# First stage of a spectral convolution with whitening: the height transform taken from whole channels by accumulating 64-row matmuls instead of from sums and differences of halves

**Trace summary.** How to read it: one execution, slowest core, us unless ns; L and a number is a source line. 1 busy time by engine, 2 the same in 40 slices (tenths; PEclk the granted TensorE clock), 3 DMA queues, 4 the chain that set the end, 5 groups by cost and what they waited for, 6 DMA issues and landing times.

```text
span 3666.7 us, 208270 instructions
## 1 busy us (share of the span) xinstructions
PE 3063.6 (84%) x84741; PEld 2066.9 (56%) x84741; DVE 2587.4 (71%) x4935; ACT 1637.8 (45%) x3624; POOL 1400.6 (38%) x1690
## 2 busy tenths in 40 slices
PE   4888888888888643256669999999999999999999
PEld 2555555555555433122247777776777777677776
DVE  3988899898888833755556666666666666666666
ACT  1433344333333322100046666666666666666665
POOL 2666666666656511445412222222222222222222
PEclk7999999999999855589989999999999999999999
DMA  9999999999999767189858889888888888888888
GB/s 207 299 296 294 300 301 302 292 299 296 295 287 287 211 84 94 13 283 355 278 187 299 299 299 300 298 299 299 300 298 299 300 299 299 298 301 297 300 299 289
DMA packets 761471, 1002.03 MB, mean 273 GB/s; under 512 B 103728, under 2 KB 464320, under 8 KB 761408
## 3 DMA queue, kind: packets, MB, share of 16 engines
q1 hardware_dynamic: 733760, 917.19, 81.0%
q10 hardware_dynamic: 27648, 83.90, 9.3%
HBM read 639.66 MB, written 361.28 MB: 273 GB/s over the span
## 4 chain that ended last, share of the span: by engine, by line
PE 63%; DVE 14%; issue 12%; DMA 5%; ACT 2%; POOL 2%; SPq 1%; DVEq 1%; POOLq 0%; ACTq 0%; another core or an unknown queue 0%
PE bank L634 15%; PE bank L614 15%; PE bank L604 12%; PE bank L618 7%; DVE reg L881 4%; DMA reg<-gram_d 4%; PE bank L444 4%; PE bank L455 4%; DVE reg L874 3%; DVE gmask L897 3%; PE bank L463 2%; PE bank L541 2%; PE bank L479 1%; ACT xh L670 1%; SPq L310 1%
## 5 line engine op out<-in xcount | busy, mean ns | idle before, releaser
L788 POOL TENSOR_TENSOR reg<-reg 128x512 f32<-128x512 f32 x512 | 752.5, 1471 | 499.1 <-PE bank L455 412.8
L670 ACT ACTIVATE xt_sb<-bank 128x512 f32<-128x512 f32 x1024 | 612.2, 598 | 700.0 <-PE bank L618 661.4
L1107 DVE SCALAR_TENSOR_TENSOR o_sb<-bank,m,mwhit 128x256 f32<-128x256 f32 x2048 | 846.6, 476 | 1.7 <-PE bank L634 1.7
L841 POOL TENSOR_TENSOR wp<-wr,tab 128x256 f32<-128x256 f32 x512 | 326.3, 637 | 1359.4 <-PE bank L634 1353.1
L1098 DVE SCALAR_TENSOR_TENSOR v_r<-v_h,tab,bank 102x512 fp32r<-102x512 f32 x512 | 382.8, 748 | 610.7 <-ACT v_h L670 610.7
L634 PEld LDWEIGHTS bank<-wp,xt_sb 64*64 64x64 f32 x32768 | 524.8, 134 | 398.6 <-issue 398.5
L881 DVE TENSOR_TENSOR reg<-xh 128x128 f32<-128x128 f32 x1024 | 592.3, 617 | 144.2 <-ACT xh L670 130.8
L614 PE MATMUL bank<-tab,reg 128*128 128x128 f32 x4096 | 644.2, 279 | 22.5 <-issue 21.9
L634 PE MATMUL bank<-wp,xt_sb 64*64 64x64 f32 x32768 | 595.1, 221 | 0.8 <-DVE o_sb L1107 0.8
L614 PEld LDWEIGHTS bank<-tab,reg 128*128 128x128 f32 x4096 | 470.3, 140 | 101.8 <-issue 40.9
L604 PE MATMUL bank<-tab,cs 128*102 128x512 f32 x1024 | 525.4, 594 | 1.9 <-DVE ey_r L1090 1.9
(11 more groups left out here) (124 smaller groups left out, 2261.5 us busy)
## 6 DMA issues: line engine op xcount, KB each, us to landing
reg<-in_x_dram SPq DMA_DIRECT2D x256, 1024.0 KB, 8.5
reg<-in_x_dram SPq DMA_DIRECT2D x512, 512.0 KB, 3.9
out_dram<-o_sb SPq DMA_DIRECT2D x512, 512.0 KB, 3.0
xh_d<-xh ACTq DMA_DIRECT2D x128, 512.0 KB
reg<-xh_d SPq DMA_DIRECT2D x128, 512.0 KB, 5.9
gram_d<-gram ACTq DMA_DIRECT2D x64, 256.0 KB
reg<-gram_d SPq DMA_DIRECT2D x64, 256.0 KB, 4.8
spec_d<-psu SPq DMA_DIRECT2D x512, 8.5 KB
```

The costliest lines, as they stand in the source:

```text
L670: copy = lambda o, i, **k: nc.scalar.activation(o, i, ACT.Copy, **k)
L788: nc.gpsimd.tensor_tensor(out=halves[:, q % 2, 1], in0=x_in[:, 2 * q:2 * q + 2, 0], in1=x_in[:, 2 * q:2 * q + 2, 1], op=ALU.subtract).then ...
L1107: ins = v.scalar_tensor_tensor(out=by_rows(o_sb[:, q, 2 * c:2 * c + 2])[:, rows], in0=bank[4 + 2 * c + rows][:, 0:W].rearrange("p (g w) -> ...
```

**Old kernel.**

| | us |
|---|---|
| runs | 3651.3, 3667.38, 3667.76 |
| median of three | 3667.38 |
| span of the profiled execution | 3666.7 |

**Task.**

```python
x = x + conv(gn(x))      # rfft2; modes kx < 32, ky < 17 only; complex 16x16 mix per head and mode; irfft2; + bias
x = x + whiten(gn(x))    # covariance of groups of 16 columns over all rows, Cholesky, whitening of each row
```

**Patch.** The height transform is taken from x itself: two matmuls a channel, one for the even rows and one for the odd rows of the height, accumulate into 64 rows of the bank (all cosines and sines of the channel). Each partition now holds two neighbouring rows of the image, so that a piece of a load is 2 KB where it was 1 KB. xh is transposed as it is, without sums over the width; the width transform accumulates over the two halves of the width, 16 + 16 modes, four pairs to a bank, and its transposes back are two a unit where they were four. The mode ky = 0 comes from the sums that ScalarE forms while it copies xh. The sums and differences on DVE and GpSimd and their buffers are gone. Rows of the tables, and of the stores and loads of spectra, are ordered anew to match.

```diff
-    par, chan, trig, i = np.unravel_index(np.arange(P), (2, 2, 2, NI))
+    chan, par, trig, i = np.unravel_index(np.arange(P), (2, 2, 2, NI))
     kx = 2 * i + par
     hk_row = hk[trig * KX + kx]
-    put("hc", hk_row.reshape(2, 2, 2 * NI, H)[:, 0, :, 0:P].transpose(2, 0, 1))
-    ew = np.zeros((P, 2, 2, BL // 2))
-    for par in range(2):
-        ew[:, par, :, 0:(KY + 1 - par) // 2] = wj.reshape(2, KY, W)[:, par::2, 0:P].transpose(2, 0, 1)
-    put("ew", ew)
+    put("hc", hk_row[0:KH].reshape(KH, P, 2).transpose(1, 2, 0))
+    put("ew", wj.reshape(2, KY, 2, P)[:, 1:KY].transpose(3, 2, 0, 1))
...
-            def loads(u, spectra=False):
+            def loads(u, first=False, spectra=False):
                 for j in range(4):
                     if spectra and j == 3:
                         spectra_out(u - 2)
-                    sp.wait_ge(*nth(f"x_used{j}", u))
-                    sp.dma_start(x_in[:, 4 * j:4 * j + 4], x_v[:, ds(u * HC + 4 * j, 4)]).then_inc(S[f"x_in{j}"], 16)
+                    if not first:
+                        sp.wait_ge(*nth("xh_mm", u * PAIRS + 2 * j - 6))
+                    sp.dma_start(x_in[:, 4 * j:4 * j + 4], x_rows[:, ds(u * HC + 4 * j, 4)]).then_inc(S[f"x_in{j}"], 16)
...
-                pe.wait_ge(*nth("sum_made", u * PAIRS + q + 1))
-                pe.wait_ge(*nth("diff_made", u * PAIRS + q + 1))
-                for par in range(2):
+                for t in range(2):
                     for c in range(2):
-                        row = KH * par + KX * c
-                        ins = mm(bank[2 + q % 2][row:row + KX, 0:W], hc[:, par], halves[:, q % 2, par, c], **one)
+                        ins = mm(bank[2 + q % 2][KH * c:KH * c + KH, 0:W], hc[:, t], x_in[:, 2 * q + c, t],
+                                 start=t == 0, stop=t == 1, skip_group_check=True)
                 ins.then_inc(S["xh_mm"], 1)
             def transposes(u, q):
 
                 pe.wait_ge(*nth("xt_copied", u * PAIRS + q - 1))
-                pe.wait_ge(*nth("xw_made", u * PAIRS + q + 1))
-                for par in range(2):
-                    ins = mm(bank[4 + q % 2][:, P * par:P * par + P], xw[:, q % 2, par], T("eye"),
-                             start=par == 0, stop=True, is_transpose=True, skip_group_check=True)
-                    if q % 2 == 0 and par == 0:
-
-                        ins.then_inc(S[f"x_used{q // 2}"], 1)
+                pe.wait_ge(*nth("xh_copied", u * PAIRS + q + 1))
+                for half in range(2):
+                    ins = mm(bank[4 + q % 2][:, P * half:P * half + P], xh[:, q, P * half:P * half + P], T("eye"),
+                             start=half == 0, stop=True, is_transpose=True, skip_group_check=True)
                 ins.then_inc(S["xt_mm"], 1)
 
             def spectra(u, i):
 
-                pe.wait_ge(*nth("xt_copied", u * PAIRS + 2 * i + 2))
-                pe.wait_ge(*nth("dt_copied", u * 4 + i))
-                if i == 1:
+                pe.wait_ge(*nth("xt_copied", u * PAIRS + 4 * i + 4))
+                pe.wait_ge(*nth("dt_copied", u * 2 + i))
+                if i == 0:
                     pe.wait_ge(*nth("rot_read", u))
-                for e in range(2):
-                    for par in range(2):
-                        row = BL * (2 * e + par)
-                        ins = mm(bank[7][row:row + BL, 0:P], ew[:, par], xht[:, (2 * i + e) % 4, par], **one)
+                for half in range(2):
+                    for e in range(4):
+                        ins = mm(bank[7][BL * e:BL * e + BL, 0:P], ew[:, half], xht[:, 4 * i + e, half],
+                                 start=half == 0, stop=half == 1, skip_group_check=True)
                 ins.then_inc(S["dt_mm"], 1)
...
-                if i == 3:
+                if i == 1:
...
-                    stage = spectra if q % 2 else spectra_back
-                    i = (q - 3) // 2 if q % 2 else (q - 4) // 2
-                    if i >= 0:
-                        stage(u, i)
+                    if q == 6:
+                        spectra(u, 0)
+                    elif q == 7:
+                        spectra_back(u, 0)
                     elif not first:
-                        stage(u - 1, i + 4)
-                    if q == 4 and not first:
-                        turned(u - 1)
+                        if q == 1:
+                            spectra(u - 1, 1)
+                        elif q == 2:
+                            spectra_back(u - 1, 1)
+                        elif q == 4:
+                            turned(u - 1)
...
-                copy(xht[:, q % 4].rearrange("p a b -> p (a b)"), bank[4 + q % 2][:, 0:W]).then_inc(S["xt_copied"], 1)
+                act.wait_ge(*nth("dt_mm", u * 2 + q // 4 - 1))
+                copy(xht[:, q].rearrange("p a b -> p (a b)"), bank[4 + q % 2][:, 0:W]).then_inc(S["xt_copied"], 1)
...
-                        act.wait_ge(*nth("xw_made", u * PAIRS + q - 4))
+                        act.wait_ge(*nth("xt_mm", u * PAIRS + q - 4))
                     act.wait_ge(*nth("xh_mm", u * PAIRS + q + 1))
-                    copy(xh[:, q], bank[2 + q % 2][:, 0:W]).then_inc(S["xh_copied"], 1)
+                    copy(xh[:, q], bank[2 + q % 2][:, 0:W],
+                         accum_out=D[:, ds(u * PAIRS + q, 1), 0]).then_inc(S["xh_copied"], 1)
...
-            with pool.Fori(0, NU) as u:
-                for q in range(PAIRS):
-                    if q % 2 == 0:
-                        pool.wait_ge(*nth(f"x_in{q // 2}", u * 16 + 16))
-                    pool.wait_ge(*nth("xh_mm", u * PAIRS + q - 1))
-                    nc.gpsimd.tensor_tensor(out=halves[:, q % 2, 1], in0=x_in[:, 2 * q:2 * q + 2, 0],
-                                            in1=x_in[:, 2 * q:2 * q + 2, 1],
-                                            op=ALU.subtract).then_inc(S["diff_made"], 1)
...
-            def halves_sum(u, q):
-                if q % 2 == 0:
-                    dve.wait_ge(*nth(f"x_in{q // 2}", u * 16 + 16))
-                dve.wait_ge(*nth("xh_mm", u * PAIRS + q - 1))
-                v.tensor_tensor(out=halves[:, q % 2, 0], in0=x_in[:, 2 * q:2 * q + 2, 0],
-                                in1=x_in[:, 2 * q:2 * q + 2, 1], op=ALU.add).then_inc(S["sum_made"], 1)
-
-            def width_halves(u, q):
-
-                dve.wait_ge(*nth("xh_copied", u * PAIRS + q + 1))
-                for par, op in enumerate((ALU.add, ALU.subtract)):
-                    ins = v.tensor_tensor(out=xw[:, q % 2, par], in0=xh[:, q, 0:P], in1=xh[:, q, P:W], op=op)
-                ins.then_inc(S["xw_made"], 1)
...
+                v.tensor_copy(
+                    D[:, ds(u * PAIRS, PAIRS)].rearrange("p n (t k) -> p n t k", t=2)[:, :, :, 1:KY],
+                    bank[6][:, 0:PAIRS * BL].rearrange("p (n t k) -> p n t k", n=PAIRS, t=2)
+                    ).then_inc(S["d_copied"], 1)
...
+            ch(v.memset(D[:, :, KY], 0.0))
+            with dve.Fori(0, NU) as u:
+                ch.enter(u, 2)
+                diagonal(u)
+                diagonal_sum(u)
+                spectrum_kept(u)
+                turned(u)
+            ch.leave(NU)
```

More of the change, by code:

```diff
@@ L36 @@
 NI = KX // 2
-COLS = dict(cut_mid=1, cut_low=1, hc=KH, ew=2 * BL, hb=2 * H, e0=W, e1=W, rot=P, fold=KW + 1, eye=P, eye32=2 * BL, dc=1, hk=1, hh=1,
+COLS = dict(cut_mid=1, cut_low=1, hc=2 * KH, ew=2 * BL, hb=2 * H, e0=W, e1=W, rot=P, fold=KW + 1, eye=P, eye32=2 * BL, dc=1, hk=1, hh=1,
             sgn=1, dcrow=1, pick=PAIRS, ones=P, mean=P)
@@ L141, in whiten_kernel @@
     ds = bass.ds
-    x_v = x.rearrange("b c (t p) w -> p (b c) t w", p=P)
     x_rows = x.rearrange("b c (p t) w -> p (b c) t w", p=P)
@@ L180, in cut @@
             return v, at + n
-        hc = T("hc").rearrange("p (a k) -> p a k", a=2)
+        hc = T("hc").rearrange("p (t k) -> p t k", t=2)
         ew = T("ew").rearrange("p (a j) -> p a j", a=2)
@@ L188, in whiten_kernel @@
         modes_in, a = cut(reg2, a, 2, B, KA * KY)
-        halves, b = cut(reg2, a, 2, 2, 2, W)
-        xw, b = cut(reg2, b, 2, 2, P)
+        xht, b = cut(reg2, a, PAIRS, 2, P)
         dt, _ = cut(reg2, b, P)
@@ L206, in whiten_kernel @@
         psu = sb("psu", [P, PAIRS, KY])
-        xht = sb("xht", [P, 4, 2, P])
+        rows_f = sb("rows", [P, 512])[:, :]
         gram = sb("gram", [P, PAIRS, 2 * BL])
@@ L211, in whiten_kernel @@
         flat = lambda t: t.rearrange("p a b -> p (a b)")
-        xh_f, xht_f, gmask_f = flat(xh[:, :, :]), xht[:, 0:2].rearrange("p a b c -> p (a b c)"), flat(gmask[:, :, :])
+        xh_f, gmask_f = flat(xh[:, :, :]), flat(gmask[:, :, :])
         root_in, root_out = (xh_f[:, i * NP:i * NP + NP] for i in range(2))
@@ L216, in whiten_kernel @@
         aug = xh_f[0:M, 3 * 512:4 * 512].rearrange("p (a b) -> p a b", a=M)
-        step_ = xht_f[0:M, :].rearrange("p (a b) -> p a b", a=M)
+        step_ = rows_f[0:M, :].rearrange("p (a b) -> p a b", a=M)
         pick = gmask_f[:, 0:NP].rearrange("p (u n) -> p u n", n=PAIRS)
```

(102 more changed lines are left out.)

**Forecast.** It took the detour through DVE to bound the first stage before, and a nearly full TensorE after: 512 pairs at 2.33 us, 1,193 against 1,246 us, later stages unchanged, giving 3,617 us, range 3,550 to 3,710 us.

**After the run.** The edit saved 1.1% of the run time.

The kernel after takes 3618.35 us (median of four, 3615.33 to 3619.3), the kernel before 3660.2 us on the same chip (median of four, 3651.3 to 3667.76). The ratio is 0.9887, with a 95% interval of 0.9863 to 0.991. The profiled execution after has a span of 3613.5 us.

A forecast was written before the change was run, and what follows sets the result against it.

The forecast's parts named there:

- faster by over 0.5%: Whole kernel: outcome given chance 0.58, beside 0.16 for within 0.5% and 0.26 for slower by over 0.5%.
- the way through DVE closed the loop before: First stage before: TensorE's width transposes wait for the DVE sums on L881, 12.2 us of 100, setting the pace.
- the 89%: First stage before: share of time DVE is busy, beside TensorE's 85%; no engine was taken as full.
- The price on TensorE: First stage: height matmuls take 64 weight columns, two instead of four side by side, adding 0.3 to 0.4 us a pair.
- the way to a slower kernel: First stage: height matmuls double in full, 2.67 us a pair, stage 1,367 us, total 3,789 us; slower by over 0.5%: 0.26.
- TensorE's sum: First stage after: 2.00 us busy a pair plus the added height matmul time, almost without a gap at 2.30 to 2.35 us.
- the limit of 1 KB pieces: First-stage loads: 299 GB/s at share 1.05 was taken as close to it; 2 KB pieces should allow 306 GB/s.
- the sum of 50 us for the first stage: First stage: 512 pairs at 2.33 us give 1,193 us against an end near 1,246 us, some 50 us less.

**Why the prediction was right.**

The prediction gave 3,617 us with a range of 3,550 to 3,710 us, from 3,667 us; measured are 3618.35 us against 3660.2 us, a ratio of 0.9887 (0.9863 to 0.991). That is the outcome "faster by over 0.5%", to which it gave a chance of 0.58. Its mechanism was right: TensorE is freed of a wait and filled with new work. That the time came within 2 us is luck, as the last point below shows.

The main cause: the first stage's pace passed from DVE, which GpSimd's differences held up, to TensorE, which the new height matmuls fill completely. A pair of channels took 2.35 us and takes 2.28 us, because the change frees TensorE of its waits and at once gives its height matmuls about 0.42 us a pair more to do. TensorE's busy time rises from 1.96 to 2.27 us a pair (836.57 us for 426 pairs, 996.11 us for 438.5).

- **That the way through DVE closed the loop before** was right. TensorE's transposes waited 114.6 us in 1,000 for the width sums on DVE. With those sums alone taken out of the old kernel it took 3597.68 us, and with GpSimd's difference alone taken out 3601.71 us, against 3662.67 and 3667.44 us.
- **What the prediction left out** is why DVE was so busy. It named the 89% and did not ask how much of it was waiting. Without GpSimd beside it, DVE's width sums take 287 ns each where they took 614, and the Gram mask 684 where it took 1,706. DVE's work without GpSimd is busy 596 us in 1,000 where it was 897, at more pairs. The Trainium skill says so in "SBUF — State Buffer", section "SBUF: two separate sides": a GpSimd operation that reads SBUF and a DVE operation with two inputs from SBUF exclude each other on a shared pair of ports for a whole instruction. The trace agrees: 0.49 us for two sums alone, 1.58 us beside a GpSimd operation.
- **The price on TensorE** was estimated at 0.3 to 0.4 us a pair. The height matmuls went from 0.67 us a pair (284.2 us for 426 pairs) to 1.09 us (476.6 us for 438.5 pairs): 0.42 us, a little above the estimate, but 1.63 times and not twice. A full doubling, the way to a slower kernel, didn't come. The Trainium skill's "TensorEngine Tiling (Array Packing)", section "When to Use Tiling", gives fourfold packing at 32 weight columns and twofold at 64; by the trace the step costs less than that factor of two.
- **TensorE's sum** was put at 2.30 to 2.35 us a pair and is 2.28, though the height matmuls cost more than estimated. The width transform and its way back, which the prediction didn't count, shrank: from 0.22 to 0.16 us and from 0.14 to 0.07 us a pair. The two misses work against each other. That TensorE sets the pace is shown by the kernel after with half its height matmuls left out: 3526.2 us, 92 us less.
- **One step that failed** is the DMA: the prediction took 299 GB/s as close to the limit of 1 KB pieces and relied on 2 KB pieces for 306 GB/s. With 1 KB pieces put back, the new kernel takes 3617.82 us against 3618.35, at 304 GB/s, and the old kernel without GpSimd's difference carried 313 GB/s in 1 KB pieces. A share of 1.05 was no sign that the loads set the pace. The pieces are worth nothing in the new kernel. In the old one 2 KB pieces alone saved about 22 us (3644.8 against 3667.44); GpSimd then waits less for loads (5.7 us in 1,000 where it was 34.7), but that this is the cause is not shown.
- **The other step that failed** is the sum of 50 us for the first stage. It set 512 times the new pace (1,193 us) against the time at which the old stage ends (1,246 us). That end holds a slow start, which the new kernel has too: the first 100 us hold 160 height instructions before and 168 after, 20 and 21 pairs, where 42.5 fit into a later 100 us. Pace against pace, its own 2.35 and 2.33 us give 512 x 0.02 = 10 us, and its 2.30 to 2.35 us give 26 to 0 us. The way to a slower kernel was priced with the same slip: 2.67 against 2.35 us a pair is 164 us more, not 121. Measured is a gain of 512 x 0.067 = 34 us from the pace, and the rest came from places that the sum doesn't name. In the two profiled executions (53 us apart, where the medians are 42 us apart) the last Gram product comes 36 us earlier (1,254.7 to 1,218.6 us). Another 9 us come from the end of the stage, where in the old kernel GpSimd scaled the weights and DVE's last sums took as long beside it; now it does that in the first 60 us. 4 us come from the short stages, and 3.5 us from the last stage, whose code is the same; these three sizes are read from the two traces and were not tested.

The height matmuls of the first 100 us (count; shortest, median and longest ns; first and last start), before and after:

```profile
L455 PE MATMUL bank<-reg,tab x160: 376/614/636, 12.2 to 98.6; 128*32 128x256 f32 x160
L448 PE MATMUL bank<-reg,tab x168: 376/430/689, 10.3 to 98.6; 128*64 128x256 f32 x168
```

The end of the stage before, DVE's timeline:

```profile
1253.34 5.96 DVE L874 TENSOR_TENSOR reg<-reg 128x512 f32<-128x512 f32 x1
1259.22 6.16 DVE L881 TENSOR_TENSOR reg<-xh 128x128 f32<-128x128 f32 x4
```

and GpSimd's:

```profile
1253.10 11.96 POOL L795 TENSOR_SCALAR reg<-reg,tab 128x2176 f32<-128x2176 f32 x2
```

One sum of 0.68 us lasts 5.96 us beside the first of GpSimd's two scalings, the next sums the other.

How much the exchange gave away: the old kernel without GpSimd's difference and with 2 KB pieces, where TensorE keeps its 32-column height matmuls, takes 3527.19 us, and its DVE waits for loads (169.5 us in 1,000) at 332 GB/s. It leaves the differences out, so it is a bound only. It lies 91 us below the new kernel, about where the new kernel came with half its height matmuls (92 us below): beyond that the loads set the pace.

**What to carry to other kernels.**

A DVE that is nearly full may be full of waiting: compare the same operation's mean with and without GpSimd working beside it before counting its time as work. When a wait is bought off with work on the engine that waited, add up that engine's whole queue, for it may be the next limit. Set a pace against a pace: the time at which a stage ends also holds its start. A DMA share near 1 does not by itself say that the loads set the pace; look for an engine that waits for them.

**What the runs showed of the hardware.**

- Beside a GpSimd operation with one tensor input (some 6 us) a DVE sum that takes 0.68 us alone took 5.96 us, as long as that operation lasted.
- Where engines waited for loads, the DMA moved 312 to 313 GB/s with 1 KB pieces (the old kernel without the width sums, and without GpSimd's difference) and 329 to 332 GB/s with 2 KB pieces (the new kernel with half its height matmuls, and the old one without GpSimd's difference).
- ScalarE's sum beside a copy is an instruction of its own, 195 ns behind each 383 ns copy of xh; ScalarE, busy 39%, had room for it.
- TensorE's granted clock was 0.97 in the mean from 100 to 1,100 us before, with the engine busy 837 us, and 1.00, the upper of its two levels, after, with the engine busy 996 us. Gaps alone don't bring it down: the old kernel without GpSimd's difference and with 2 KB pieces had 1.00 as well, busy 902 us.
